# A new order for the first fifth of every engine's calls, and new PSUM banks, in a decoder-layer kernel

## The chip, the cores and the metric

The kernel runs on one core of one Trainium2 chip. Its metric is the device time of one execution in microseconds (us). TensorE (PE in the profile) multiplies matrices and writes into PSUM, which has 8 banks; VectorE (DVE), ScalarE (ACT) and GpSimd (POOL) work on what lies there or in SBUF; SyncE (SP) issues most of the DMA transfers. Each engine runs its own instructions strictly in the order in which they are written, and engines wait for each other by semaphores.

## The reference

One decoder layer over 16 sequences of 128 tokens with 128 features, in float32. Cut to what matters:

```
# self part, with residuals inside
x1 = x + min_gru(rmsnorm(x))                 # three 128x128 products, tanh, a scan over the tokens
x2 = x1 + sliding_attention(rmsnorm(x1))     # 16 heads of 8 features, causal within the 128 tokens
x3 = x2 + glu_ffn(rmsnorm(x2))               # silu(x Wgate^T) * (x Wup^T), 512 wide, then Wout
y1 = layernorm(x + x3)
# cross attention to a context of 128 tokens, one head
y2 = layernorm(y1 + softmax(y1 Wq^T (ctx Wk^T)^T / sqrt(128) + mask) (ctx Wv^T + bv))
# two of eight experts for each token, weighted by the softmax of the router
out = layernorm(y2 + sum_e p_e * (y2 Wi[e]) Wo[e])
```

## The kernel before

A tile is one sequence, 128 tokens by 128 features, so there are 16 tiles, and each goes through the same steps. Every step is a small function that takes the tile's number, such as `gru_turn(k)`. At the end of each engine's block stands a long list of calls, written out by hand, some hundreds on each engine: that list is the engine's order, and the tiles are interleaved in it. Nothing is scheduled at run time.

The steps of a tile, with the engine and the line of the profile: `gru_squares` and `gru_normalize` (ACT, L1626 and L1631, with a power on POOL between them, L464), `gru_turn` (PE transpose, L843), `gru_gates` (PE, L857), `gru_tanh` (ACT, three passes, L1656 to L1658), `gru_input`, `gru_scan` and `gru_out` on DVE; then `qkv_squares`, `qkv_normalize`, `qkv_turn`, `qk_project` (PE, L877) and `v_project` (L885). Queries and keys are split into three bf16 parts: `qk_high` and `qk_middle` (ACT, L1679 and L1684), `qk_rest_of` (DVE) and `qk_low` (POOL, L531). SP saves these parts to a scratch in DRAM (`parts_save`, L324 and L327) and reads them back, replicated, into `q_stack` and `k_stack` (`parts_stack`, six transfers, L343 and L344). `scores(k, n)` (PE, L898 and L900) makes a quarter of the scores, `maxima` (DVE, L2373) their row maxima, `max_split` (POOL, L512 to L518) splits those in three, `max_turn` (PE, L908) and `max_copy` (ACT, L1702) turn them, and `max_stack` (SP, L351) puts them beside the queries. `scores_turned` (PE, L920) makes the scores again with the maxima already taken off, `exponentials` (ACT, L1707) and `keep_causal` (POOL) follow, and `att_values` (PE, L931) multiplies by the values. Then come `ffn_gate`, `ffn_up` (L966) and `ffn_down` (L989), the cross attention (`xat_turn`, `xat_scores`, `xat_turn_probs`, `xat_copy_probs` on ACT at L1763, `xat_values` on PE at L1029, `xat_out` on DVE at L2442) and the experts (`moe_experts`, L1048; `moe_scale`, the passes that make `terms`, ACT L1786; `moe_mix`, DVE L2488). Weights are turned on PE by `w_gru` and its like (L774) and copied out by ACT or DVE (`w_gru` on DVE: L2295). `keep_busy` (L780) multiplies a tile of zeros.

PSUM banks are handed out by hand as well. Each fill of a bank by TensorE has a name and a number, the table `HOME` gives its bank, and `READER` names the semaphore that counts the reads of it. `bank_free` (L263) walks along TensorE's order, remembers who held a bank last, and makes the next fill wait for that holder's reader:

```
def bank_free(eng, fill, k):
    bank = HOME[fill][k]
    if bank in held:
        after(eng, *held[bank])
    held[bank] = READER[fill], k + 1
```

Of the kernel before, what the change touches and what calls it, by code (L numbers as in the profile page):

```python
# [5 lines left out]
P = 128  # L6
# [3 lines left out]
FF = 4  # L10
# [20 lines left out]
    "w_gru": "2",  # L31
    "gru_turn": "7455706504066707",
    "gru_gates": "7431366450220243",
    "ctx_turn": "6627551266212665",
    "gru_turn_back": "1360443042236564",
    "w_qkv": "7",
    "w_kq": "6",
    "w_ox": "4",
    "qkv_turn": "1477471341642702",
    "qk_project": "0475522332560402",  # L40
    "ctx_project": "5202401366532130",
    "v_project": "1510703113465040",
    "w_ei": "3",
    "w_ej": "6",
    "w_up": "4",
    "w_m0": "1",
    "w_gate": "2",
    "scores": "7375127346416464464006263177462347453702725737411561374136154741",
    "w_out": "1",
    "w_m1": "3",  # L50
    "max_turn": "0733676753272014",
    "probs": "1253375302654215141224305043056252132667606715514420064630475353",
    "att_values": "7115176432677644",
    "att_back": "2165553615073161",
    "att_turn": "7556512500323114",
    "att_project": "2150451511303176",
    "ffn_turn": "2311103401270355",
    "ffn_gate": "3135771537616652",
    "ffn_up": "2751004754337761",
    "ffn_down": "0456041034420435",  # L60
    "xat_turn": "4766266562723700",
    "xat_scores": "2701531432023504",
    "xat_turn_probs": "6211666161324675",
    "xat_values": "6764657031222315",
    "moe_turn": "7031353722563024",
    "moe_logits": "1046370767550127",
    "moe_experts_0": "4765762352145340",
    "moe_experts_1": "6230412652727353",
}
WEIGHTS = ("w_gru", "w_qkv", "w_kq", "w_ox", "w_ei", "w_ej", "w_up", "w_m0", "w_gate", "w_out", "w_m1")  # L70
# [63 lines left out]
def decoder_layer(nc, x, ctx, mask, w_mix, Wg, bg, Wv, bv, Wd, bd, w_attn, Wqkv, Wo, w_ffn, Wgate, Wup,  # L134
# [4 lines left out]
    with ExitStack() as stack:  # L139
# [116 lines left out]
        def after_all(eng, *waits):  # L256

            for name, n in waits:
                after(eng, name, n)

# [12 lines left out]
        def _(sp):  # L273
# [17 lines left out]
            load_x(0)  # L291
            load(raw[:, R_GRU, :], Wg, "w_in_a")
            load(raw[:, R_GRU + 2, :], Wd, "w_in_a")
            for n, v in enumerate((bg, bv, bd)):
                load_column(3 + n, v, "w_col_a")
            load_column(1, w_attn, "w_col_q")
            load_x(1)
            load_ctx(0)
            load(raw_xk[:], xWk, "w_in_x")
            load(raw_xq[:], xWq, "w_in_x")  # L300
            load(raw[:, R_XWV, :], xWv, "w_in_o")
            load(raw[:, R_WO, :], Wo, "w_in_o")
            load_x(2)
            load_column(2, w_ffn, "w_col_f")
            load(raw[:, R_GATE:R_GATE + FF, :], Wgate.rearrange("(n p) k -> p n k", p=P), "w_in_g")
            load(raw[:, R_UP:R_UP + FF, :], Wup.rearrange("(n p) k -> p n k", p=P), "w_in_u")
            load(raw[:, R_WI:R_WI + EXPERTS, :], Wi.rearrange("e d h -> d e h"), "w_in_e")
            load(wmo_sb[:], Wmo.rearrange("e h d -> h e d"), "w_in_m")
# [4 lines left out]
            def load_small():  # L313
                load(mask_sb[:], mask, "w_small")
                load(wr_sb[:], Wr, "w_small")
                load(xbv_sb[:], xbv.rearrange("(a n) -> a n", a=1).to_broadcast([P, P]), "w_small")
# [113 lines left out]
        def _(pool):  # L430
# [35 lines left out]
            def gru_power(k):  # L466
                b = k % 2
                power(ss[:, 0, b:b + 1], rs[:, 0, b:b + 1], "gru_ss", k, "gru_rs", "gru_xn")
# [2587 lines left out]
```

## Time and profile before

| | |
|---|---|
| median of 3 runs | 226.24 us (225.37 to 226.35) |
| profiled execution | 226.2 us, its span 224.2 us |
| busy of the span | PE 93%, weight loads (PEld) 77%, DVE 82%, ACT 77%, POOL 63% |
| chain that ended last | PE 57%, DVE 16%, ACT 9%, issue 7%, DMA 5%, SP's queue 4%, POOL 2% |

All times count from the start of the span. A row of a timeline says when an instruction, or a run of alike ones, started, how long it took, its engine and line, and in brackets how long the engine idled ahead of it and for whom. The granted clock of TensorE was 1.00, the upper of its two levels, in every stretch up to 212 us.

### The profile page before, as it was taken

To read this page: it belongs to the slowest core of one execution; us is meant where nothing else is said; L and a number is where in the kernel's file an instruction comes from. 1 tells how busy PE (TensorE), PEld (TensorE's weight loads), DVE (VectorE), ACT (ScalarE), POOL (GpSimd) and SP (SyncE) were. 2 spreads that over 40 slices of the span, in tenths; PEclk is the share of its full clock that TensorE was granted. 3 is DMA by queue.
4 is the path that set the end of the run, shared out by engine and by line. 5 is a ranking of instruction groups with operands and counts; after the bars stand their busy time and mean duration, and the time that the engine had idled before them with its cause. 6 is when DMAs were issued, how large, how long until landed. Compare 5 with 4: busy or idle time off the path is not lost.

```text
span 224.2 us, 6948 instructions
## 1 busy us (share of the span) xinstructions
PE 207.9 (93%) x2170; PEld 173.5 (77%) x2170; DVE 184.0 (82%) x667; ACT 172.2 (77%) x663; POOL 140.7 (63%) x302
## 2 busy tenths in 40 slices
PE   7889999999999999999999999999998999998840
PEld 3569988998988799799778988798795898874310
DVE  3673775479879799987998999989997897999984
ACT  4799987986898796889699889986677867646730
POOL 5454545637568765777468766974648847548452
PEclk9999999999999999999999999999999999999997
DMA  4998645575732424002300464434560000000001
GB/s 101 258 263 196 175 112 127 142 163 115 178 110 52 105 55 108 0 7 49 108 1 16 107 165 107 121 99 107 139 151 7 6 24 15 16 0 1 12 24 35
DMA packets 33715, 20.05 MB, mean 89 GB/s; under 512 B 20496, under 2 KB 31248, under 8 KB 33680
## 3 DMA queue, kind: packets, MB, share of 16 engines
q1 hardware_dynamic: 32992, 19.35, 34.6%
q8 instruction: 18, 0.29, 0.6%
q10 hardware_dynamic: 688, 0.26, 0.4%
q14 instruction: 17, 0.14, 0.2%
HBM read 14.16 MB, written 5.24 MB: 87 GB/s over the span
## 4 chain that ended last, share of the span: by engine, by line
PE 57%; DVE 16%; ACT 9%; issue 7%; DMA 5%; SPq 4%; POOL 2%; POOLq 0%; DVEq 0%; ACTq 0%
PE ps L966 8%; PE ps L931 5%; PE ps L843 5%; PE ps L1048 5%; PE ps L898 4%; PE ps L920 4%; PE ps L989 4%; DMA k_stack<-qk_scratch 3%; PE ps L877 3%; PE ps L857 3%; PE ps L900 2%; DVE acc L2488 2%; PE ps L780 2%; PE ps L1029 2%; SPq L343 2%
## 5 line engine op out<-in xcount | busy, mean ns | idle before, releaser
L2373 DVE TENSOR_REDUCE neg_max<-ps 128x4 f32<-128x512 f32 x64 | 43.1, 677 | 4.9 <-PE ps L900 4.6
L1707 ACT ACTIVATE probs<-ps 128x512 f32<-128x512 f32 x64 | 38.5, 607 | 4.2 <-PE ps L920 3.9
L464 POOL TENSOR_TENSOR lrs<-mv,neghalf 128x1 f32<-128x1 f32 x48 | 26.6, 555 | 23.9 <-DVE mv L2418 8.4
L464 POOL TENSOR_TENSOR rs<-ss,neghalf 128x1 f32<-128x1 f32 x48 | 27.2, 569 | 21.3 <-ACT junk L1626 21.0
L966 PE MATMUL ps<-xT,guT 128*128 128x128 f32 x256 | 34.0, 276 | 0.0
L1048 PE MATMUL ps<-w_moe,y2T 128*128 128x512 f32 x64 | 32.6, 599 | 0.4 <-ACT terms L1786 0.4
L966 PEld LDWEIGHTS ps<-xT,guT 128*128 128x128 f32 x256 | 31.2, 192 | 0.3
L524 POOL TENSOR_SCALAR_AFFINE_SELECT probs<-probs 128x600 f32<-128x600 f32 x32 | 24.3, 760 | 7.5 <-ACT probs L1707 7.2
L898 PE MATMUL ps<-k_stack,q_stack 125*128 125x128 bf16 x256 | 24.9, 219 | 1.2 <-DMA k_stack<-qk_scratch 1.0
L920 PE MATMUL ps<-q_stack,k_stack 128*128 128x128 bf16 x256 | 24.8, 219 | 0.0
L920 PEld LDWEIGHTS ps<-q_stack,k_stack 128*128 128x128 bf16 x256 | 18.9, 99 | 3.8 <-issue 2.3
L1786 ACT ACTIVATE terms<-ps,moe_c 128x128 f32<-128x128 f32 x64 | 18.3, 371 | 4.2 <-DVE moe_c L2483 4.0
L1631 ACT ACTIVATE xn<-x_all,rs 128x128 f32<-128x128 f32 x48 | 19.6, 412 | 2.2 <-POOL rs L464 1.9
L898 PEld LDWEIGHTS ps<-k_stack,q_stack 125*128 125x128 bf16 x256 | 18.1, 98 | 2.8 <-DMA k_stack<-qk_scratch 1.9
L900 PE MATMUL ps<-above,identb 128*128 128x296 bf16 x64 | 18.7, 292 | 0.0
L931 PE MATMUL ps<-probs,values 128*32 128x128 f32 x512 | 17.3, 275 | 0.1
L989 PE MATMUL ps<-outT,hidden 128*128 128x128 f32 x128 | 17.1, 277 | 0.1
L989 PEld LDWEIGHTS ps<-outT,hidden 128*128 128x128 f32 x128 | 15.8, 191 | 1.4 <-DVE hidden L2402 0.7
L1626 ACT ACTIVATE junk<-x_all 128x129 f32<-128x129 f32 x48 | 15.3, 321 | 1.8 <-DVE x_all L2361 0.6
L531 POOL TENSOR_TENSOR qk_parts<-qk_rest,qk_parts 128x256 bf16<-128x256 f32 x16 | 11.1, 694 | 7.0 <-ACT qk_parts L1684 6.9
L931 PEld LDWEIGHTS ps<-probs,values 128*32 128x32 f32 x512 | 13.1, 109 | 3.1 <-issue 1.5
L536 POOL TENSOR_TENSOR term_pairs<-terms 128x256 f32<-128x256 f32 x16 | 11.6, 728 | 4.7 <-ACT terms L1786 4.6
(156 smaller groups left out, 585.5 us busy)
## 6 DMA issues: line engine op xcount, KB each, us to landing
q_stack<-qk_scratch SPq DMA_DIRECT2D x48, 96.0 KB
k_stack<-qk_scratch SPq DMA_DIRECT2D x48, 96.0 KB
qk_scratch<-qk_parts SPq DMA_DIRECT2D x16, 192.0 KB, 2.7
ctx_sb<-in_ctx_dram SPq DMA_DIRECT2D x4, 256.0 KB, 3.7
qk_scratch<-qk_parts SPq DMA_DIRECT2D x16, 64.0 KB, 2.6
out_dram<-x_all SPq DMA_DIRECT2D x16, 64.0 KB, 1.6
x_all<-in_x_dram SPq DMA_DIRECT2D x2, 256.0 KB, 3.1
raw<-in_L_ffn_Wi_dram SPq DMA_DIRECT2D x1, 512.0 KB, 5.4
```

Source lines behind the costliest of these rows:

```text
L464: nc.gpsimd.tensor_tensor(dst, src, neghalf[:], ALU.pow).then_inc(S[rsd], 1)
L524: nc.gpsimd.affine_select(out=later, in_=later, compare_op=ALU.is_ge, fill=0.0, base=MROWS, pattern=[[0, 2 * QUARTER], [1, P - MROWS]], ch ...
L898: nc.tensor.matmul(home[:, h, :], q_stack[0:SROWS, r, QUARTER * n + h, :], k_stack[0:SROWS, r, QUARTER * n + h, :], start=(h == 0), stop=F ...
L900: nc.tensor.matmul(home[:, :, MROWS + 1:P], identb[:], above[:, :, MROWS + 1:P], start=False, stop=True).then_inc(S["max_scores_ps"], 1)
L920: last = nc.tensor.matmul(home[:, j, :], k_stack[:, r, h, :], q_stack[:, r, h, :], start=True, stop=True)
L931: last = nc.tensor.matmul(view("att_values", k)[COLS * j:COLS * j + COLS, r, :], values[:, b, t, QUARTER * r + j, :], probs[:, b, 2 * r + ...
L966: last = nc.tensor.matmul(view(fill, k)[:, n, :], guT[:, g, n * P:(n + 1) * P], xT[:, 1, b, :], start=True, stop=True)
L989: last = nc.tensor.matmul(view("ffn_down", k)[:, 0, :], hidden[:, b, n, :], outT[:, n, :], start=(n == 0), stop=(n == FF - 1))
L1048: nc.tensor.matmul(as_one(view(fill, k)), y2T[:, b, :], w_moe[:, 4 * n:4 * n + 4, :], start=True, stop=True).then_inc(S[("moe_m0_ps", "moe ...
L1631: nc.scalar.activation(xn[:, n, b, :], src, ACT.Copy, scale=rs[:, n, b:b + 1]).then_inc(S[done], 1)
L1707: nc.scalar.activation(probs[:, b, n, :, :], view("probs", 4 * k + n), ACT.Exp, scale=HD ** -0.5).then_inc(S["att_p"], 1)
L2373: nc.vector.tensor_reduce(neg_max[:, b, QUARTER * n:QUARTER * n + QUARTER], view("scores", 4 * k + n), AX_X, ALU.max, negate=True).then_in ...
```

## The change

The calls are the same. Up to about the first scores of tile 4, a fifth of the way, the lists of all five engines are written in another order; behind that, a few calls have changed places with a neighbour, and the rest of each list stays. Ahead of `att_values(2)` TensorE has done the same set of calls in both. `HOME` gives new banks to all fills of the whole program, in the early part and behind it; `WEIGHTS` lists the weight fills in their new order, and `keep_busy` writes to bank 7 in place of 0. Some waits go that another wait implies (TensorE's wait-only instructions fall from 381 to 319, POOL's from 131 to 33), and two come in on ACT, in `gru_squares` and `qk_middle`. SP's `load_small` is cut into three calls, which stand in three places. The code lies some 40 to 45 lines lower on PE, ACT and DVE, so L843 of before is L887 now.

```diff
 HOME = {
-    "gru_turn": "7455706504066707",
+    "gru_turn": "0212560350614420",
...
-    "scores": "7375127346416464464006263177462347453702725737411561374136154741",
+    "scores": "5257065124456427265560305440213100107632027426722260016030520004",
...
-    "xat_turn": "4766266562723700",
+    "xat_turn": "0451261602106333",
...
-    "moe_experts_0": "4765762352145340",
+    "moe_experts_0": "3723727365323312",
...
             parts_save(2)
+            load_mask()
             max_stack(0)
             parts_stack(2)
...
             parts_save(4)
+            load_ctx(3)
+            load_wr()
             max_stack(2)
             parts_stack(4)
-            load_ctx(3)
             parts_save(5)
-            load_small()
             max_stack(3)
+            load_xbv()
             parts_stack(5)
...
-                after_all(pool, (ready, k + 1), (used, k - 1))
...
             def att_values(k):
                 b = k % 2
-                after(pe, "max_v", k + 1)
                 after(pe, "att_kept", 2 * (k + 1))
...
+            gru_turn(0)
             w_gru()
-            gru_turn(0)
             gru_turn(1)
             gru_gates(0)
             gru_gates(1)
...
-            max_split(0)
-            qkv_power(5)
...
+            max_split(3)
             qk_low(5)
-            max_split(3)
```

Three places of the order follow. The first is the start of TensorE's list; `raw` holds weights as they are loaded, `xn` a normalised tile. Before:

```order
L780 MATMUL ps_0<-warm 128x512 x9
L774 MATMUL ps_2<-ident,raw 128x128 x3
L843 MATMUL ps_7<-ident,xn 128x128
L843 MATMUL ps_4<-ident,xn 128x128
L857 MATMUL ps_7<-xT,gruT 128x128 x3
L857 MATMUL ps_4<-xT,gruT 128x128 x3
L843 MATMUL ps_6<-ident,ctx_sb 128x128
L843 MATMUL ps_5<-ident,xn 128x128
```

and now:

```order
L824 MATMUL ps_7<-warm 128x512 x9
L887 MATMUL ps_0<-ident,xn 128x128
L818 MATMUL ps_1<-ident,raw 128x128 x3
L887 MATMUL ps_2<-ident,xn 128x128
L901 MATMUL ps_1<-xT,gruT 128x128 x3
L901 MATMUL ps_2<-xT,gruT 128x128 x3
L887 MATMUL ps_0<-ident,ctx_sb 128x128
L887 MATMUL ps_1<-ident,xn 128x128
```

The turn of tile 0 stands ahead of that of the GRU weights (`ident,raw` x3), whose DVE copy, `gruT`, the gates need.

The second is ScalarE's list around the normalisation of tile 1 ahead of its attention; `x1_all` marks the second normalisation, so `junk,ss<-x1_all` are its squares and `xn<-x1_all,rs` is `qkv_normalize(1)`. Before, from `ctx_copy_kv(0)` to `ctx_copy_kv(1)`:

```order
L1747 COPY ctx_kv<-ps_5 128x256
L1626 ACTIVATE junk,ss<-x1_all 128x129
L1742 COPY ctxT<-ps_2 128x128
L1656 ACTIVATE gru_t<-ps_1,half_b 128x128
L1657 ACTIVATE gru_t<-ps_1,cols 128x128
L1658 ACTIVATE gru_t<-ps_1,half_b 128x128
L1631 ACTIVATE xn<-x_all,rs 128x128
L1742 COPY ctxT<-ps_7 128x128
L1631 ACTIVATE xn<-x1_all,rs 128x128
L1747 COPY ctx_kv<-ps_2 128x256
```

and now, from `w_ox` to `gru_normalize(5)`:

```order
L1644 COPY oxT<-ps_1 128x256
L1665 ACTIVATE junk,ss<-x1_all 128x129
L1784 COPY ctxT<-ps_3 128x128
L1720 CAST qk_parts<-ps_7 128x2x128
L1665 ACTIVATE junk,ss<-x_all 128x129
L1669 ACTIVATE xn<-x1_all,rs 128x128
L1726 CAST qk_parts<-qk_rest 128x2x128
L1687 COPY xT<-ps_5 128x128
L1789 COPY ctx_kv<-ps_0 128x256
L1784 COPY ctxT<-ps_3 128x128
L1714 COPY qkv_xT<-ps_1 128x128
L1669 ACTIVATE xn<-x_all,rs 128x128
```

The tanh passes (`gru_t`) of tile 3 have left the stretch between the squares and the normalisation of tile 1; `qk_high(0)` (`qk_parts<-ps_7`) has come into it.

The third is TensorE's list near the end. The first row is `moe_experts(12, 0)`, the third `xat_turn(15)`, the fourth `xat_turn_probs(14)`, the fifth `xat_values(14)`. Before:

```order
L1048 MATMUL ps_5<-w_moe,y2T 128x512
L1048 MATMUL ps_2<-w_moe,y2T 128x512
L843 MATMUL ps_0<-ident,y1 128x128
L843 MATMUL ps_7<-ident,xat_p 128x128
L1029 MATMUL ps_1<-ctx_kv,xat_pT 128x128
L1018 MATMUL ps_4<-ctx_kv,y1T 128x128
```

and now:

```order
L1087 MATMUL ps_3<-w_moe,y2T 128x512
L1087 MATMUL ps_1<-w_moe,y2T 128x512
L887 MATMUL ps_3<-ident,y1 128x128
L887 MATMUL ps_5<-ident,xat_p 128x128
L1068 MATMUL ps_5<-ctx_kv,xat_pT 128x128
L1057 MATMUL ps_3<-ctx_kv,y1T 128x128
```

No instruction moved here; `xat_turn(15)` now writes to the bank that `moe_experts(12, 0)` fills two rows ahead of it.

## Rows read from the trace of the kernel before

**Rows 1.** The page's busy time, share of the span and instructions of each engine.

```profile
PE 207.9 (93%) x2170; PEld 173.5 (77%) x2170; DVE 184.0 (82%) x667; ACT 172.2 (77%) x663; POOL 140.7 (63%) x302
```

**Rows 2.** Stretches: length, then PE, PEld, DVE, ACT, POOL busy, clock, DMA share, GB/s.

```profile
10.00:40.00 30.00, 28.92 (x283) 25.26 (x282) 19.46 (x45) 27.39 (x113) 15.05 (x33) 1.00 0.70 180
40.00:60.00 20.00, 20.00 (x257) 18.66 (x256) 15.20 (x42) 16.37 (x58) 12.33 (x30) 1.00 0.66 152
60.00:200.00 140.00, 137.70 (x1555) 118.67 (x1554) 124.88 (x459) 111.70 (x427) 96.14 (x200) 1.00 0.27 68
200.00:212.00 12.00, 10.26 (x43) 5.64 (x43) 11.13 (x68) 7.96 (x36) 7.01 (x13) 1.00 0.02 6
```

**Rows 3.** Timeline of ACT, PE, DVE, 4.7 to 7 us: start, length, instruction, [idle before].

```profile
4.79 0.40 ACT L1631 ACTIVATE xn<-x_all,rs 128x128 f32<-128x128 f32 x1 [0.38 <-POOL rs L464]
...
5.05 0.85 PE L774 MATMUL ps<-ident,raw 128*128 128x128 f32 x3
5.69 0.64 PE L843 MATMUL ps<-ident,xn 128*128 128x128 f32 x2
6.02 0.62 DVE L2295 TENSOR_SCALAR gruT<-ps,cols 128x384 f32<-128x384 f32 x1 [1.96 <-PE ps L774]
...
6.69 0.71 PE L857 MATMUL ps<-xT,gruT 128*128 128x128 f32 x4 [0.36 <-DVE gruT L2295]
```

**Rows 4.** Timeline of ACT, 15 to 17.2 us.

```profile
15.40 0.26 ACT L1742 COPY ctxT<-ps 128x128 f32<-128x128 f32 x1
...
16.74 0.44 ACT L1631 ACTIVATE xn<-x_all,rs 128x128 f32<-128x128 f32 x1
```

**Rows 5.** Timeline of POOL, SP's queue and PE, 28 to 38 us.

```profile
28.18 0.68 POOL L464 TENSOR_TENSOR rs<-ss,neghalf 128x1 f32<-128x1 f32 x1 [0.69 <-ACT junk L1626]
28.82 0.19 POOL L512 CAST nm_parts<-neg_max 128x16 bf16<-128x16 f32 x1
...
30.59 0.86 SPq L351 DMA_DIRECT2D q_stack<-nmT  x1
31.56 0.38 SPq L343 DMA_DIRECT2D q_stack<-qk_scratch  x1
...
37.43 0.39 PE L898 MATMUL ps<-k_stack,q_stack 125*128 125x128 bf16 x4
```

**Rows 6.** Timeline of PE, 50 to 53.2 us: scores(4,0) and att_values(2).

```profile
50.76 0.40 PE L898 MATMUL ps<-k_stack,q_stack 125*128 125x128 bf16 x4
...
53.09 0.32 PE L931 MATMUL ps<-probs,values 128*32 128x128 f32 x4
```

**Rows 7.** Timeline, PE's fill and the last reader of its new bank, three pairs.

```profile
90.78 0.68 DVE L2373 TENSOR_REDUCE neg_max<-ps 128x4 f32<-128x512 f32 x1
91.33 0.39 PE L898 MATMUL ps<-k_stack,q_stack 125*128 125x128 bf16 x4
...
137.19 0.40 ACT L1658 ACTIVATE gru_t<-ps,half_b 128x128 f32<-128x128 f32 x1
137.21 0.33 PE L843 MATMUL ps<-ident,xn 128*128 128x128 f32 x1
...
141.37 0.68 DVE L2373 TENSOR_REDUCE neg_max<-ps 128x4 f32<-128x512 f32 x1
141.96 0.39 PE L920 MATMUL ps<-q_stack,k_stack 128*128 128x128 bf16 x4
```

**Rows 8.** Timeline of ACT, PE and DVE, 203 to 206 us.

```profile
203.41 1.14 ACT L1786 ACTIVATE terms<-ps,moe_c 128x128 f32<-128x128 f32 x4
204.07 0.27 PE L843 MATMUL ps<-ident,y 128*128 128x128 f32 x1
...
204.81 0.49 PE L1029 MATMUL ps<-ctx_kv,xat_pT 128*128 128x128 f32 x2 [0.35 <-ACT xat_pT L1763]
...
205.39 0.35 DVE L2442 SCALAR_TENSOR_TENSOR z<-ps,xat_l,y1b 128x128 f32<-128x128 f32 x1
```

More of the change, by code:

```diff
@@ L63 @@
[L63 to L66, printed above, removed]
-    "moe_experts_0": "4765762352145340",
-    "moe_experts_1": "6230412652727353",
+    "gru_turn": "0212560350614420",
+    "w_gru": "1",
+    "gru_gates": "1252071732437012",
+    "ctx_turn": "0335353666526761",
+    "w_qkv": "4",
+    "gru_turn_back": "2516411766014640",
+    "w_ox": "1",
+    "qkv_turn": "7150034401617242",
+    "w_kq": "4",
@@ new lines @@
+    "qk_project": "7705334113321102",
+    "w_gate": "4",
+    "ctx_project": "0626432415315162",
+    "w_up": "7",
+    "w_ei": "3",
+    "v_project": "1470127217741335",
+    "w_ej": "2",
+    "w_m0": "0",
+    "scores": "5257065124456257265560305440213100107632027426722260016030520004",
+    "w_m1": "5",
+    "w_out": "2",
+    "max_turn": "0423005621242530",
+    "probs": "2042176225541564154312367746307232126044060774422515053253061416",
+    "att_values": "6445331137743206",
+    "att_back": "1340326766121210",
@@ L301, in _, with load_wg @@
[L301 to L308, printed above, removed]
+            def load_wg():
+                load(raw[:, R_GRU, :], Wg, "w_in_a")
@@ L1108, in _ @@
             w_m1()
+            v_project(1)
+            v_project(2)
+            qkv_turn(3)
+            w_out()
+            max_turn(0)
+            qk_project(3)
+            gru_turn_back(5)
             ctx_project(6)
-            max_turn(0)
-            qkv_turn(3)
+            scores(1, 0)
             gru_turn(7)
+            scores(1, 1)
             ctx_project(7)
-            ctx_turn(8)
-            gru_turn(8)
-            scores(1, 0)
-            gru_turn_back(5)
-            ctx_turn(9)
@@ L1119, in _ @@
-            scores(1, 1)
-            qk_project(3)
+            qkv_turn(4)
             scores(1, 2)
+            scores(1, 3)
             scores_turned(0, 0)
             scores_turned(0, 1)
-            scores(1, 3)
-            qkv_turn(4)
-            v_project(2)
+            qk_project(4)
+            ctx_turn(8)
             scores_turned(0, 2)
+            scores_turned(0, 3)
+            gru_turn(8)
             v_project(3)
-            ctx_project(8)
+            gru_turn_back(6)
@@ L1834, in _ @@
-            qkv_copy(2)
-            qk_middle(1)
-            v_copy(0)
-            gru_tanh(4)
-            qk_high(2)
+            gru_normalize(6)
+            gru_tanh(4)
+            gru_normalize(7)
+            qkv_copy(2)
+            gru_squares(8)
+            qk_middle(1)
+            gru_copy(6)
+            qkv_squares(3)
+            ctx_copy(4)
+            w_gate()
+            qk_high(2)
+            ctx_copy_kv(2)
+            gru_tanh(5)
+            ctx_copy(5)
+            w_ej()
```

574 lines of the change are left out of this document (293 added, 281 removed).

## The prediction

> **What bounds the kernel now.** I read the busy times of the engines first. TensorE is busy for 207.9 us of the 224.2 us span, VectorE for 184.0, ScalarE for 172.2 [rows 1]. Such shares average over stretches with different limits, so the table by stretches comes next [rows 2]. From 10 to 40 us ScalarE works 27.39 of 30 us, TensorE 28.92, VectorE only 19.46: ScalarE, which carries normalisations, copies out of PSUM and the tanh of the first tiles, decides there which of them comes through first. From 40 to 60 TensorE has no idle time at all, 20.00 of 20.00; from 60 to 200 it has 2.3 us of idle in 140, with VectorE at 124.88 (89%). From 200 to 212 the roles turn: VectorE 11.13 of 12, TensorE 10.26. The chain of work that ended last tells the same, TensorE for most of it and VectorE in the tail.
>
> So time can be won in the first 40 us by giving TensorE its inputs sooner, and what is won must then survive 150 us in which each engine keeps its old order.
>
> **The change part by part.** The mark I use is the place where TensorE has done the same set of calls in both orders: just ahead of att_values(2), at 53.09 us before [rows 6].
>
> *The head loses.* Before, TensorE turned the GRU weights at 5.05 us, as it waited for the first normalised tile, and then turned tiles 0 and 1 (5.69) [rows 3]. Now the turn of tile 0 stands first. Its input, the normalised tile, ends at 4.79 + 0.40 = 5.19; with 0.06 for the hand-over and 0.21 for one of the three weight turns at that point's pace (0.64 / 3), the weight turns start near 5.47 instead of 5.05, so 0.42 later. VectorE's gruT (6.02) and the first gates (6.69) follow by the same 0.42; VectorE's rows_k copy, which stood first, now runs behind gruT and costs nothing, as VectorE is half idle there. ScalarE adds gru_squares(3) ahead of tanh(0); walking its rows, tile 0's parts of q and k come about 0.6 us late. Its first scores have 0.2 us to spare or lack 0.2: nothing, on TensorE.
>
> *ScalarE's order gains.* Between the squares of tile 1 and its qkv_normalize stood three tanh passes, a GRU normalisation and two context copies, from 15.40 to 16.74 [rows 4], 1.34 us; the second excerpt of the order shows that all but one copy have gone behind, and so have qk_middle(0) and a copy of keys and values that stood ahead of the squares (about 0.3 less, once those that came in front are put against them). The normalisation of tile 1 so comes about 1.6 us sooner. The same sum for tiles 2 and 3 gives 1.3 and 1.9, and by them qk_project(3) and qk_project(4) come some 2.8 sooner.
>
> *The chain through the row maxima gains.* Before, max_split(0) on GpSimd (28.82) stood behind a power of 0.68 us that itself started late, at 28.18; on SP the six issues of tile 2's stack (from 31.56) stood behind max_stack(0) (30.59), which waits for that split [rows 5]. Now the split goes first and its maxima are 0.8 to 1.0 sooner, so both come about 0.7 sooner, and so does scores(2,0), 37.43 before. From there the tiles follow: the scores of tile 3 1.3 us sooner, those of tile 4 (50.76 before) 1.6.
>
> *The sum at the mark.* TensorE's idle time from 10 to 40 is 1.08 us [rows 2]; if the head's 0.42 is lost and only that idle goes, 0.66 is won. If everything moves like tile 4's scores, 1.6 is. Walking TensorE's calls up to the mark in the new order with their durations from before, each held back by its input as above, I get there at 51.9: **-1.2 us**, between -0.6 and -1.6. I take 1.2 as TensorE's calls have slow members in that stretch (matmuls that stood behind a late weight load) which a better order shortens too.
>
> *Waits that are dropped, loads that move.* Most of the instructions that go on TensorE and GpSimd are waits alone. Each was already met by an older wait; none has an idle time of its own in the trace, so 0. SP's small loads are spread over three places, each ahead of a stack that waits for data anyhow: 0 as long as SP waits there, 0.4 us (one issue, as in [rows 5]) if not. qk_low(5) now stands behind max_split(3); the split's four steps push it about 1 us back, and tile 5's stack then lands about when its scores want it: 0, with 0.3 as the upper end.
>
> *The banks take back.* HOME is new for the whole program, while the order behind the mark is nearly the old one. So each fill can be set against the moment at which the last reader of its new bank was done in the trace of before. With the old HOME no fill misses that moment. With the new one nine fills between 91 and 142 us do: the first is scores(8,1), which starts at 91.33 while its bank's last maximum ends at 90.78 + 0.68 = 91.46, 0.13 late; the largest is qkv_turn(13), 137.21 against a tanh that ends at 137.19 + 0.40 = 137.59, 0.38 late; the last scores_turned(10,1), 141.96 against 141.37 + 0.68 = 142.05 [rows 7]. Together 1.6 us. How much of it stays can't be seen in the trace: nothing, if TensorE merely waits where it would have waited a little later (it idles 2.3 us from 60 to 200 as it is [rows 2]), all of it if each wait pushes the readers as well. I take **+0.4**, a quarter, since these readers are VectorE and ScalarE instructions in a backlog, which a later TensorE doesn't push back; ends 0 and +1.6.
>
> *One bank wait in the tail.* xat_turn(15) starts at 204.07, half a microsecond after moe_experts_0(12), whose bank it now shares. That bank is free when the four terms passes end, 203.41 + 1.14 = 204.55. Behind it on TensorE stands the turn of tile 14's probabilities, and then come ScalarE's copy, xat_values(14) (204.81) and VectorE's xat_out (205.39) [rows 8]. From there VectorE works almost without a gap, on the chain that ends last. So 204.55 - 204.07, **+0.5**, passes to the end; 0 if VectorE pulls other work forward, which its fixed order doesn't let it.
>
> Sum on the profiled execution (226.2 us, of which 2.0 lie around the span; the median is 226.24, the same): 226.2 - 1.2 + 0.4 + 0.5 = **225.9 us**.
>
> **The rivals.**
> - *The gain is kept whole.* VectorE, not TensorE, carries what lies behind the mark: a TensorE that waits for a bank then only uses up its slack, and the xat_turn(15) wait meets a VectorE that is still busy. For it: VectorE is the busier engine in the tail and 89% busy from 60 to 200; its own shift ahead of tile 4's maxima is about 1.5. Against: TensorE's 137.70 of 140 there, and the tail's step at 205.39, which waits for TensorE. Time 226.2 - 1.5 = 224.7. The Trainium skill ("Perfetto Trace Analysis", section "Identifying the Most-Contended Engine") says that the busy share of matmuls is a bad measure of TensorE, and to judge it by its weight loads; by that rule VectorE's 82% stands above the 77% of the weight loads [rows 1] and this rival would be the forecast. The windows without idle time on TensorE speak against it here.
> - *Slower: the banks cost what they miss.* Each of the nine waits pushes its readers too, since TensorE has no slack between 40 and 200, and the seam gains only its idle time: 226.2 - 0.6 + 1.6 + 0.5 = 227.7. It decides once the bank waits, with the tail's, exceed the gain at the mark by 1.1 us.
> - *Nothing arrives.* The front's gain is lost in SP's queue: stacks go out one issue after another, and if tile 5's or a later one's doesn't come sooner, the old time returns: 226.2. The row for it is the stack that waits behind max_stack [rows 5]; against it, the new order brings max_stack(0) forward itself.
>
> **How the numbers follow.** Forecast 225.9 has 0.43, the whole gain 0.32, the slower case 0.20, nothing 0.05. A measurement of this kernel can tell about 0.5%, 1.1 us: faster is below 225.1, slower above 227.4. The forecast and "nothing" lie within: 0.48 same, 0.32 faster, 0.20 slower. The forecast's own bounds are 226.2 - 1.6 = 224.6 and, with half of the waits that stay open, 226.2 - 0.6 + 0.8 + 0.5 = 226.9. The range goes to 224.2 (the whole gain with tile 4's 1.6, and 0.4 of the slow matmuls that go with it) and to 227.9 (the slower case with 0.2 for SP), which leaves out about 2 in 10.
>
> **What would show it.** In the profile after: the first gates near 7.1; scores(2,0) near 36.6; att_values(2) near 51.9, and TensorE's idle from 10 to 40 well under 1 us. Behind it, qkv_turn(13) with an idle time ahead of it, put down to a tanh, and xat_turn(15) with one put down to the terms pass. If att_values(2) is no sooner than 52.5, the walk through the head was wrong; if it is sooner by 1.2 and the end isn't, the nine waits decide; if VectorE's last idle times in the tail shrink by as much as TensorE's grow, the first rival was right.

## The result, and the profile after

The changed kernel takes 231.47 us (median of 4 runs, 231.0 to 232.2) against 226.05 of the kernel before (median of 4), a ratio of 1.0247 with an interval of 1.0206 to 1.0288: slower by 2.5%, where 225.9 was forecast and 227.9 was the upper end. The profiled execution took 232.2 us, its span is 230.4. (Ratios here leave disturbed runs out, so a median of all runs can stand higher than its ratio says.)

The page of the changed kernel, busy times and the chain of work that ended last, answers to [rows 1]:

```profile
PE 212.7 (92%) x2170; PEld 174.0 (76%) x2170; DVE 183.7 (80%) x667; ACT 173.4 (75%) x663; POOL 140.7 (61%) x302
...
PE 71%; DVE 7%; ACT 7%; DMA 5%; issue 4%; SPq 3%; POOL 1%; POOLq 0%; ACTq 0%; DVEq 0%
```

The other engines do the same work in the same time to about 1.2 us. TensorE makes the same 2170 matmuls, but is "busy" for 212.7 us instead of 207.9, and the chain runs through it for 71% instead of 57%. The matmuls are the same ones; something stretches them. The stretches, with the columns of [rows 2]:

```profile
10.00:40.00 30.00, 28.41 (x272) 24.70 (x271) 19.88 (x46) 26.99 (x110) 16.21 (x34) 1.00 0.68 176
40.00:60.00 20.00, 19.03 (x241) 17.34 (x240) 13.46 (x35) 15.33 (x55) 10.96 (x28) 1.00 0.55 137
60.00:200.00 140.00, 138.81 (x1545) 117.15 (x1545) 122.57 (x448) 112.44 (x424) 93.52 (x197) 1.00 0.29 71
200.00:212.00 12.00, 10.42 (x64) 7.49 (x62) 10.79 (x59) 6.45 (x28) 7.66 (x16) 1.00 0.01 3
...
220.00:224.00 4.00, 3.04 (x6) 0.79 (x5) 3.27 (x18) 1.48 (x7) 1.10 (x2) 0.59 0.09 27
```

From 10 to 40 TensorE makes 272 matmuls where it made 283, and is idle for longer: there is no gain there at all. From 60 to 200 it is idle for only 1.2 us (2.3 before) and still gets through 10 fewer matmuls. So there is a loss up to 60 us, which shows as idle time, and one behind it, which doesn't. Set against the starts in the trace of before, TensorE's calls are late by 2.26 us at att_values(2) (55.36), by 4.60 at xat_values(12) (197.12), by 5.17 at xat_turn(15), by 5.49 at the start of moe_experts(15, 0), and TensorE ends 6.38 later (223.04 against 216.66). xat_values(12) in the kernel before, then in the changed one:

```profile
192.52 0.39 PE L1029 MATMUL ps<-ctx_kv,xat_pT 128*128 128x128 f32 x2
...
197.12 0.39 PE L1068 MATMUL ps<-ctx_kv,xat_pT 128*128 128x128 f32 x2
```

**The head.** Timeline of the changed kernel, as in [rows 3]:

```profile
4.79 0.92 ACT L1669 ACTIVATE xn<-x_all,rs 128x128 f32<-128x128 f32 x2 [0.38 <-POOL rs L503]
...
5.34 0.45 PE L887 MATMUL ps<-ident,xn 128*128 128x128 f32 x1
5.58 0.54 PE L818 MATMUL ps<-ident,raw 128*128 128x128 f32 x3
...
7.01 0.79 PE L901 MATMUL ps<-xT,gruT 128*128 128x128 f32 x5 [0.77 <-DVE gruT L2337]
...
6.24 0.62 DVE L2337 TENSOR_SCALAR gruT<-ps,cols 128x384 f32<-128x384 f32 x1 [3.54 <-PE ps L818]
```

The gates start 0.32 late, near the 7.1 that was foretold.

**Tile 1's parts.** Around qkv_normalize(1), and then qk_high(1) (`qk_parts<-ps`), qk_rest_of(1) and qk_middle(1) (`qk_parts<-qk_rest`); ACT and DVE of the changed kernel:

```profile
15.39 0.40 ACT L1669 ACTIVATE xn<-x_all,rs 128x128 f32<-128x128 f32 x1
...
19.51 0.38 ACT L1720 CAST qk_parts<-ps 128x256 bf16<-128x256 f32 x1
...
21.57 0.43 ACT L1726 CAST qk_parts<-qk_rest 128x256 bf16<-128x256 f32 x1
...
20.42 0.68 DVE L2357 COPY q_stack<-rows_q 128x2048 bf16<-128x2048 bf16 x1
21.02 0.42 DVE L2408 TENSOR_TENSOR qk_rest<-ps,qk_parts 128x256 f32<-128x256 f32 x1
```

and the last three of these steps in the kernel before:

```profile
19.33 0.38 ACT L1679 CAST qk_parts<-ps 128x256 bf16<-128x256 f32 x1
...
20.66 0.41 ACT L1684 CAST qk_parts<-qk_rest 128x256 bf16<-128x256 f32 x1
...
19.74 0.42 DVE L2367 TENSOR_TENSOR qk_rest<-ps,qk_parts 128x256 f32<-128x256 f32 x1 [0.65 <-ACT qk_parts L1679]
```

The normalisation is 1.35 us sooner (15.39 against 16.74 [rows 4]), as ScalarE's list promised. Further along tile 1's chain nothing is left: qk_high(1) is 0.18 later, since tanh passes and copies now stand ahead of it; qk_rest_of(1) is 1.28 later, behind a copy of rows of 0.68 us on VectorE; qk_middle(1) is 0.91 later.

**The queue of SP.** POOL, SP's queue and PE of the changed kernel, as in [rows 5] and [rows 6]; L370 is max_stack, L346 a part of a save, L362 the first transfer of a stack, the loads of L271 are load_ctx(3) and load_wr:

```profile
29.14 0.20 POOL L557 CAST nm_parts<-neg_max 128x16 bf16<-128x16 f32 x1 [1.20 <-DVE neg_max L2414]
...
31.14 0.87 SPq L370 DMA_DIRECT2D q_stack<-nmT  x1
...
38.31 0.73 SPq L370 DMA_DIRECT2D q_stack<-nmT  x1
...
42.39 0.47 SPq L346 DMA_DIRECT2D qk_scratch<-qk_parts  x1
42.89 0.76 SPq L271 DMA_DIRECT2D ctx_sb<-in_ctx_dram  x1
43.70 0.98 SPq L271 DMA_DIRECT2D wr_sb<-in_L_ffn_Wr_dram  x1
44.72 0.74 SPq L370 DMA_DIRECT2D q_stack<-nmT  x1
46.91 0.33 SPq L362 DMA_DIRECT2D q_stack<-qk_scratch  x1
...
37.99 0.38 PE L942 MATMUL ps<-k_stack,q_stack 125*128 125x128 bf16 x4
...
52.52 0.40 PE L942 MATMUL ps<-k_stack,q_stack 125*128 125x128 bf16 x4 [0.52 <-DMA k_stack<-qk_scratch]
...
55.36 0.86 PE L974 MATMUL ps<-probs,values 128*32 128x128 f32 x24
```

and the longest pieces of its chain of waits in that stretch:

```profile
42.39 4.51 DMA qk_scratch<-qk_parts
49.28 3.20 DMA k_stack<-qk_scratch
```

max_split(0) now stands first, but starts 0.31 later, because the last of its maxima ends 0.81 later (29.07 against 28.26). From there SP hands the lateness on: max_stack(1) goes out at 38.31 (36.95 before), so the save of tile 4's parts behind it ends its issue late, takes 4.51 us to land with a load of the context right behind it, and the stack of tile 4, which needs it, can only start at 46.91 (44.97 before, right behind max_stack(2)). scores(4,0) waits for that stack: 52.52 against 50.76.

**Bank waits.** Two of them in the changed kernel, ACT first, then PE: att_project(3) at 74.52, whose bank the exponentials at 73.76 read last, and qkv_turn(13), whose bank the tanh at 141.21 reads:

```profile
73.76 0.62 ACT L1749 ACTIVATE probs<-ps 128x512 f32<-128x512 f32 x1
...
141.21 0.40 ACT L1698 ACTIVATE gru_t<-ps,half_b 128x128 f32<-128x128 f32 x1
...
73.59 1.05 PE L1029 MATMUL ps<-outT,hidden 128*128 128x128 f32 x8
74.52 0.46 PE L997 MATMUL ps<-oxT,att_oT 128*128 128x128 f32 x2
...
141.75 0.30 PE L887 MATMUL ps<-ident,xn 128*128 128x128 f32 x1 [0.34 <-ACT gru_t L1698]
```

Both fills start 0.14 us after the end of the reader (74.38 and 141.61). The first shows no idle time, as the eight matmuls ahead of it still drain; the row of the fill is only a little longer (0.46 for a pair that takes 0.38 elsewhere). That is how waits hide in "busy". Each fill's start set against the end of its bank's last reader, from 55 to 200 us: in the trace of before 17 fills start within 0.165 us of it, in the trace after 72. Of these 72, 41 start between 0.142 and 0.148 us after that end (8 of the 17 before), as the two above do, which points to a wait that was just released; only 5 of the 72 have more than 0.02 us of idle time ahead of them.

**The tail.** ACT and PE of the changed kernel, as in [rows 8]:

```profile
207.95 1.14 ACT L1828 ACTIVATE terms<-ps,moe_c 128x128 f32<-128x128 f32 x4
...
209.24 0.30 PE L887 MATMUL ps<-ident,y 128*128 128x128 f32 x1 [0.47 <-ACT terms L1828]
...
219.00 0.33 PE L887 MATMUL ps<-ident,y 128*128 128x128 f32 x1 [1.43 <-DVE y L2386]
...
219.99 3.06 PE L1087 MATMUL ps<-w_moe,y2T 128*128 128x512 f32 x4
```

xat_turn(15) waits for the terms as foretold. The last four expert matmuls take 3.06 us, where 1.96 was enough before (from 214.70). The granted clock is 1.00 up to 220 us and 0.59 from 220 to 224, between its two levels of 2.4 and 1.2 GHz; this kernel's last matmuls, behind an idle time of 1.43 us, reach into that stretch. In the trace of before the clock falls there too (0.67 from 220 to 224), but TensorE was done at 216.66. So 1.1 of the 4.8 us more "busy" time are the lower clock.

### The profile page after: what moved, and what is told of

It reads as the page before. It is cut to its first block, busy times and chain, and to the rows that moved or that the text cites. A ratio compares the mean times of both kernels' runs of the same rounds, so it can differ in the third digit from the quotient of the medians.

```text
span 230.4 us, 6791 instructions
## 1 busy us (share of the span) xinstructions
PE 212.7 (92%) x2170; PEld 174.0 (76%) x2170; DVE 183.7 (80%) x667; ACT 173.4 (75%) x663; POOL 140.7 (61%) x302
## 4 chain that ended last, share of the span: by engine, by line
PE 71%; DVE 7%; ACT 7%; DMA 5%; issue 4%; SPq 3%; POOL 1%; POOLq 0%; ACTq 0%; DVEq 0%
PE ps L1008 11%; PE ps L1087 10%; PE ps L887 7%; PE ps L1029 6%; PE ps L974 5%; PE ps L942 5%; PE ps L964 5%; PE ps L901 3%; DMA k_stack<-qk_scratch 3%; PE ps L944 3%; PE ps L921 2%; DMA qk_scratch<-qk_parts 2%; PE ps L824 2%; PE ps L997 2%; PE ps L1068 2%
## 5 line engine op out<-in xcount | busy, mean ns | idle before, releaser
L1749 ACT ACTIVATE probs<-ps 128x512 f32<-128x512 f32 x64 | 37.9, 604 | 5.0 <-PE ps L964 4.8
L1087 PE MATMUL ps<-w_moe,y2T 128*128 128x512 f32 x64 | 33.8, 620 | 0.0
L964 PE MATMUL ps<-q_stack,k_stack 128*128 128x128 bf16 x256 | 24.1, 219 | 0.1
L964 PEld LDWEIGHTS ps<-q_stack,k_stack 128*128 128x128 bf16 x256 | 18.0, 99 | 4.6 <-issue 2.2
L1029 PE MATMUL ps<-outT,hidden 128*128 128x128 f32 x128 | 17.2, 277 | 0.0
```

The costliest lines, as they stand in the source:

```text
L964: last = nc.tensor.matmul(home[:, j, :], k_stack[:, r, h, :], q_stack[:, r, h, :], start=True, stop=True)
L1029: last = nc.tensor.matmul(view("ffn_down", k)[:, 0, :], hidden[:, b, n, :], outT[:, n, :], start=(n == 0), stop=(n == FF - 1))
L1087: nc.tensor.matmul(as_one(view(fill, k)), y2T[:, b, :], w_moe[:, 4 * n:4 * n + 4, :], start=True, stop=True).then_inc(S[("moe_m0_ps", "moe ...
L1749: nc.scalar.activation(probs[:, b, n, :, :], view("probs", 4 * k + n), ACT.Exp, scale=HD ** -0.5).then_inc(S["att_p"], 1)
```

## The experiments

Two kinds of edits return below. *Spread banks*: every fill gets the bank whose last reader has been done for longest, by the times of a trace. *Implied waits out* ("few waits"): a wait is left out if other waits on the way already imply it. A program's instructions that only wait number 767 in the kernel before and 610 in the changed one.

**Banks or orders?** First the changed kernel with its own banks up to att_values(2) and spread banks behind (all data waits written out, as the bank waits no longer imply them), and the reverse, the orders of before with the changed kernel's banks behind that call:

```
# after_spread_banks (orders of after)        # before_new_banks_late (orders of before)
-    "gru_turn": "0212560350614420",          -    "gru_turn": "7455706504066707",
+    "gru_turn": "0212560353214011",          +    "gru_turn": "7455706500614420",
...                                           ...
```

> The changed kernel with all its orders, but behind att_values(2) every fill of TensorE gets the bank that has been free for the longest time; the waits on data that the bank waits had implied are written out. Bank theory: at the mark the time stays late by 2.3 us, behind it the losses of about 2.5 us up to 147 us and the 0.6 us at xat_turn(15) go, so 228 to 228.8 us. Rival, order theory: the late start at the mark shifts engines against each other and the late losses follow from it whatever the banks: 231 to 231.5 us.

> The kernel before with all its orders, and the changed kernel's banks for the fills behind att_values(2) alone. Bank theory: nothing changes up to the mark, and behind it come 2.5 us and, at xat_turn(15), 0.5 us: about 229 us. Order theory: the banks cost only what shows as an idle time, under 0.5 us: 226 to 226.6 us.

Measured: 229.12 us (ratio 1.0141 [1.0085, 1.0197]) and 232.92 (1.0278 [1.0216, 1.034]). The first comes close to the bank theory's 228 to 228.8. On the old orders, and with as many waits as in the kernel before (767), the new banks alone cost 6 us, as much as the whole change; the expectation of about 229 was far too low. In that trace TensorE is 0.79 us late at att_values(2), though nothing has changed up to there, so that much two executions can differ by; and 4.83 at xat_values(12). Not all of the 6 us are waits for banks: the last four expert matmuls take 3.66 us in place of 1.96, at a granted clock of 0.57 from 220 to 224 us:

```profile
220.00:224.00 4.00, 3.87 (x6) 1.30 (x6) 3.27 (x19) 0.65 (x4) 1.29 (x3) 0.57 0.06 16
```

(The excerpt of the change has two digits of the new `scores` row wrong: it begins with 52570651244562572.)

**SP's loads.** The changed kernel with the context load and the small loads back in their old places:

```diff
             parts_save(4)
-            load_ctx(3)
-            load_wr()
             max_stack(2)
             parts_stack(4)
+            load_ctx(3)
             parts_save(5)
-            max_stack(3)
+            load_mask()
+            load_wr()
             load_xbv()
+            max_stack(3)
```

> The changed kernel with SP's four moved loads put back where they stood before (context load 3 behind the stack of tile 4, the three small ones ahead of max_stack(3)). Load theory: the stack of tile 3, whose landing took 6.4 us (5.2 before) as the 256 KB context load went out into it, lands about 1.2 us sooner, the save of tile 4 too; TensorE's stalls ahead of scores(3,0) (0.45 us) and scores(4,0) (0.52 us) go, and 0.5 to 1.0 us are won: 230.5 to 231.0 us. Rival: the stacks are late because max_stack(1) is late in SP's queue, and nothing changes: 231.5 us.

Measured: 232.54 (1.0287 [1.0227, 1.0347]), no gain. Without the load behind it the save of tile 4 still holds the stack up (42.65 to 46.58, 3.9 us), as max_stack(1) was late (38.59). What the load does to the save isn't shown: over the traces of the new orders with the load behind it, the save takes 2.9 to 4.5 us to land, on the old orders, without it, 2.1 to 4.2.

**Spread banks on the old orders.** The kernel before with every fill spread and all data waits written out:

```diff
-    "scores": "7375127346416464464006263177462347453702725737411561374136154741",
+    "scores": "7276215247413050231251725747755225202763360464732013261742342525",
...
             def ffn_gate(k):
+                after(pe, "ffn_xT", k + 1)
```

> The kernel before with all its orders, and for every fill the bank that has been free for the longest time; the waits that banks had implied are written out. Bank theory: 32 fills of the kernel before started within 0.16 us of the last read of their bank; they stop waiting, and 0.3 to 1.0 us are won: 225.0 to 225.7 us. Order theory: nothing, 226.0 us.

Measured: 228.14 (1.005 [1.002, 1.0079]), a little slower, though now 1 fill in place of 17 starts just behind its reader. So taking those 17 away won nothing, and something in this kernel cost 1 us; what differs beside the banks is its waits, 842 instructions that only wait in place of 767.

**Which fills pay?** On the orders of before with the new banks behind att_values(2), either the 24 fills that miss their release are moved to free banks, or the 160 that come up to 0.4 us behind it. The edit is again in HOME alone, but for the data waits, which both write out (826 and 830 instructions that only wait).

> The kernel before with its own orders and the changed kernel's banks behind att_values(2) (which took 232.9), but the 24 fills that by the trace of before come ahead of their bank's release moved to a bank that is long free; 76 fills are left that come less than 0.2 us behind the release. Forecast's theory: only a fill that misses the release pays, so the time falls to that of before, 226 to 227. Rival: a bank that was freed less than about 0.15 us ago makes TensorE wait too; then most of the loss stays, 229.5 to 232.

> The counterpart: the same banks behind att_values(2), but the 160 fills that by the trace of before come 0 to 0.4 us behind the release are moved to banks that are longer free, and 16 of those that miss the release are left (8 more came right by the moves). Forecast's theory: the misses are what costs, so the time stays at 231 to 233. Rival (near releases cost): most of the loss goes, 227 to 229.

Measured: 231.8 (1.0278 [1.0197, 1.0358]) and 231.35 (1.024 [1.0184, 1.0297]). Neither half carries the loss: with either gone, most of it stays. The first run bore out the rival, the second the forecast's theory, so neither theory holds for both. By the traces 56 fills still start within 0.165 us of a release in the first and 25 in the second (61 with all new banks, 1 with spread ones). From att_values(2) to xat_values(12), ahead of the lower clock, the lateness grows by 4.0 us with all new banks, 3.3 without the misses and 2.6 without the near ones, one profile each: so the near ones, which the forecast put at nothing, cost as well. That a wait that goes brings TensorE sooner to the next would explain why so much stays, but isn't shown.

**The waits that were dropped.** The changed kernel with every data wait that it had dropped written out, once with its own banks and once with the early banks spread as well as the late ones:

```diff
             def gru_power(k):
+                after(pool, "gru_xn", k - 1)
...
             def ffn_gate(k):
+                after(pe, "ffn_xT", k + 1)
```

> The changed kernel with its own orders and banks; only every data wait that it had dropped (because another wait implies it) is written out again. Theory: a wait that is met already costs nothing, in either direction, so 231.5 us as the changed kernel, within 1 us. Rival: the waits that went hold up an engine's run of instructions in a way that the trace doesn't show as idle time, and then the time moves by more than 1 us.

> The changed kernel with all data waits written out, and every fill of the whole program, the early ones too, in the bank that has been free longest. With the banks spread only behind att_values(2) it took 229.1. Theory: the early banks wait for their readers as the late ones do (in the changed kernel some thirty fills ahead of 53 us start within 0.165 us of the release), so tile 0's first scores come sooner than 25.1 and att_values(2) stands at 53 to 53.5 instead of 53.9; time 227.5 to 228.5. Rival: the early loss is that of the orders alone (tile 0's calls behind those of tiles 3 to 5, weights ahead of the first scores): att_values(2) stays near 53.9 and the time at 229.

Measured: 234.25 (1.0387 [1.0301, 1.0474]) and 230.87 (1.0209 [1.0127, 1.0291]). The first moved by 2.8 us (1.4% by the ratios, between 0.4 and 2.4) with 211 more instructions that only wait, which speaks against met waits that are free. In the second the time came out above both expectations, but att_values(2) stands at 53.95, where it stood with the late banks alone spread (53.87), as its rival said, though the fills ahead of 53 us that start within 0.165 us of a release fell from 40 to 18: the early banks aren't what makes the mark late. Orders and banks have to be compared with the waits alike, which the next four do:

```diff
         def after(eng, name, n):
-            if n > 0:
-                eng.wait_ge(S[name], n)
+            if n > waited.get((id(eng), name), 0):
+                waited[id(eng), name] = n
+                if n not in IMPLIED[eng.engine.value].get(name, ()):
+                    eng.wait_ge(S[name], n)
```

> The kernel before, its orders and banks unchanged; every wait that other waits imply is left out on all engines, so that 250 instructions are left that only wait, in place of 767 (PE 116 of 381, DVE 36 of 116, ACT 38 of 92, POOL 13 of 131, SP the same 47). The last runs gave 234.25 us with 821 such instructions on the changed kernel's orders and banks against 231.47 with 610. Theory now: a wait that is met still takes its engine's time, so this one is faster than before, 223 to 225. Rival (the prediction's): a met wait costs nothing, 226.0 within 0.7, and the 2.8 us between those two came from the runs' own spread.

> The changed kernel, its orders and banks unchanged, in the same form: 250 instructions that only wait in place of 610 (PE 107 of 319, DVE 36 of 116). If a met wait costs time: 229 to 230.5. If not: 231.5. Against before_few_waits it shows what orders and banks together cost when the number of waits is the same.

> The orders of before, every fill in the bank that has been free longest, and the same few waits (277 that only wait). Spread banks alone had given 228.1, with 823 such waits. If it was the waits that made that run slower than before, this one comes to the time of before_few_waits or up to 1 us under it; if spread banks themselves cost (other than by waits), it stays 1 to 2 us above.

> The changed kernel's orders, every fill in the bank that has been free longest, and the same few waits (271 that only wait). If the new banks are what made the change slow, it comes within 1 us of before_spread_few_waits (what is left is the new orders' own cost at att_values(2), 0.8 us and up), near 225 to 226. If the new orders lose by themselves, it stays 3 us or more above before_spread_few_waits.

A fifth, with the orders of before and the new banks behind att_values(2), came with the next group:

> before_few_waits (224.4, orders of before) with the changed kernel's banks behind att_values(2). With the old number of waits this cost 6 us (232.9 against 226.9). Theory: the banks by themselves make most of the loss, 228.5 to 230.5. Rival: with few waits each bank wait is cheaper, as between after_few_waits and after_spread_few_waits (2.0 us): 226 to 227.

| orders | banks | only waiting | median, us | ratio to before |
|---|---|---|---|---|
| before | own | 250 | 224.42 | 0.9917 [0.989, 0.9945] |
| before | spread | 277 | 224.43 | 0.9923 [0.9894, 0.9952] |
| before | new behind att_values(2) | 239 | 228.86 | 1.0141 [1.0112, 1.017] |
| after | own | 240 | 229.88 | 1.0121 [1.0066, 1.0176] |
| after | spread | 271 | 227.83 | 1.0044 [1.0006, 1.0081] |

Read down the table by its ratios, as each stands against the kernel before in its own round: new banks on the old orders cost 2.2% or 5.1 us (4.2 to 6.0), new orders with spread banks 1.2% or 2.7 (1.7 to 3.8), both together, the early banks included, 2.0% or 4.6 (3.2 to 6.0). Each is a loss of its own, and they don't add. Why they don't isn't shown; it is not that fewer fills come close to a release, which are 72 in the changed kernel and 71 in the third row. The first row, 1.9 us under the kernel before by its ratio, is the best kernel of the study along with the second. The page's busy times of the first and the third:

```profile
PE 206.9 (93%) x2170; PEld 172.9 (78%) x2170; DVE 183.0 (82%) x667; ACT 172.0 (77%) x663; POOL 140.5 (63%) x302
```

```profile
PE 209.8 (93%) x2170; PEld 172.7 (76%) x2170; DVE 184.0 (81%) x667; ACT 172.1 (76%) x663; POOL 140.0 (62%) x302
```

and qkv_turn(13) in the third, with the tanh ahead of it:

```profile
139.07 0.40 ACT L1845 ACTIVATE gru_t<-ps,half_b 128x128 f32<-128x128 f32 x1
...
139.52 0.33 PE L1015 MATMUL ps<-ident,xn 128*128 128x128 f32 x1 [0.36 <-ACT gru_t L1845]
```

The busy time alone grows by 2.9 us with the banks, for the same matmuls, of which the last four take 1.96 us in both, and the wait of the forecast is there on the old orders too. The Trainium skill ("Perfetto Trace Analysis", section "Matmuls") has independent matmul groups rotate through different PSUM banks, so that the evacuation of one overlaps the next. The table agrees with it: the new banks, which come back to a bank just as it is read (71 fills within 0.165 us, 19 with the old ones), cost 2.2%. It also shows where the gain ends: the old banks, rotated enough, gain nothing from more (0.9923 against 0.9917).

**Where do the orders lose?** On the changed orders with spread banks and few waits, one suspect was undone at a time, and the banks spread anew for each:

```diff
# after_maxima1_first, VectorE
-            gru_input(6)
             gru_out(5)
-            gru_scan(6)
             maxima(1, 1)
             maxima(1, 2)
             maxima(1, 3)
+            gru_input(6)
+            gru_scan(6)
# after_tile0_first, ScalarE (and qkv_turn(0), scores(0, 0) forward on TensorE)
+            ctx_copy(0)
+            gru_normalize(3)
+            qkv_squares(0)
             gru_squares(4)
...
+            qkv_normalize(0)
             gru_tanh(2)
```

> after_spread_few_waits (227.8) with one thing of VectorE's order undone: gru_input(6) and gru_scan(6), 0.87 us together, go behind the four maxima of tile 1 instead of ahead of three of them. Theory: max_stack(1), late by 0.8 to 1.4 us in the changed orders, holds up everything behind it in SP's queue (parts_stack(3), parts_save(4), parts_stack(4)), and so scores(4,0), where the gain of the orders so far is lost; then max_stack(1) comes about 0.9 sooner, scores(4,0) 0.5 to 0.9 sooner, and the time falls to 226.9 to 227.3. Rival: stack(4) is set by its own transfer or by tile 4's parts, and the time stays at 227.8.

> after_spread_few_waits (227.8) with tile 0 brought forward: on ScalarE its squares, normalisation, copy and parts stand ahead of the squares of tiles 4 to 6 again, on TensorE qkv_turn(0) ahead of gru_turn_back(1), and w_ej and w_m0 behind scores(0,0). Theory: scores(0,0) comes 0.8 us sooner or more (from 25.0 to 26.5 in the runs so far to 24.3), and if the whole chain of stacks hangs on it the time falls to 226.5 to 227. Rival: the later chain sets the mark anyway, and the time stays at 227.8 though scores(0,0) is sooner.

> Both edits together. If the two lateness causes add: 225.5 to 226.5. If one chain sets the mark, no better than the better of the two. If the orders lose by something else: 227.8.

Measured: 226.57 (1.0035 [1.0006, 1.0064]), 228.62 (1.0045 [1.0011, 1.0079]) and 227.51 (1.0053 [1.0019, 1.0087]), against 1.0044 [1.0006, 1.0081] without either. No ratio differs from it: inconclusive for the time, and neither theory is borne out. The traces show what became of the first. Its maxima come sooner (tile 1's last three are one run from 33.64 to 35.55), and max_split(1) 1.2 us sooner, but max_stack(1) only 0.4, no more than tile 0's first scores come sooner in this trace (26.11 against 26.52): max_turn(1) stands at the same place of TensorE's list, behind other calls. The first scores of tiles 0 and 1 in the trace with both edits:

```profile
24.51 0.38 PE L1109 MATMUL ps<-k_stack,q_stack 125*128 125x128 bf16 x4 [0.44 <-DMA k_stack<-qk_scratch]
```

```profile
32.50 0.39 PE L1109 MATMUL ps<-k_stack,q_stack 125*128 125x128 bf16 x4
```

Tile 0's are near the old time (24.30; 25.22 in the trace with the edit of tile 0 alone), tile 1's are still 1.4 late (31.09 before), and att_values(2) 1.55. What stays open is which of the remaining calls hold tile 1; several do in turn.

**Whose waits cost?** The kernel before with implied waits out on TensorE alone (381 only-waiting instructions become 116), and on VectorE, ScalarE and GpSimd alone (339 become 87).

> The kernel before, orders and banks unchanged; implied waits left out on TensorE alone (381 instructions that only wait become 116), the other engines' waits as they were. All engines together gave 0.9917. Theory: TensorE is busy all through, so its waits are what costs: 0.992 to 0.994. Rival: TensorE's sequencer runs ahead of the matmuls and hides a met wait; the gain came from the other engines: 0.998 to 1.000.

> The counterpart: implied waits left out on VectorE (116 to 36), ScalarE (92 to 38) and GpSimd (131 to 13) alone, TensorE's as they were. Theory (TensorE's waits cost): 0.998 to 1.000. Rival (the others' waits cost, since their hand-overs stand in the chains between engines): 0.992 to 0.994.

Measured: 0.9953 [0.9927, 0.9979] and 0.9948 [0.9925, 0.9971]. Neither theory: both halves bring about 1.1 us, 4 to 5 ns for each wait left out. Their sum, 1.0%, agrees within the intervals with the 0.8% of all engines.

## Why the prediction was wrong, step by step

- *The head loses 0.42 at the gates, nothing at the first scores.* The first half came (0.32), though its 0.64 / 3 took the row of the two tiles' turns for that of the three weight turns (0.85). The second failed: scores(0,0) starts 0.98 late, as tile 0's copies and parts come 1.0 to 1.2 us late instead of 0.6, and w_ej and w_m0 now stand ahead of it.
- *ScalarE's order gains.* Right in size for the step that was walked (1.35 of 1.6), wrong in where the walk ended. The sum was carried over from qkv_normalize to qk_project; qk_project(3) and (4) are 1.45 sooner, not 2.8, and tile 1's parts are later than before, held by VectorE's own new order.
- *The chain through the row maxima gains 0.7.* Failed. The split had been brought forward past a power, but it waited for maxima that hang on the late first scores, and max_stack(0) is 0.55 later. scores(2,0) came at 37.99 instead of 36.6, and TensorE's idle time from 10 to 40 us rose to 1.59 instead of falling well under 1.
- *The sum at the mark, -1.2.* The first of the two terms that failed: +2.26 in the profile, the other way. The text named this outcome as "the walk through the head was wrong". Seven profiles with the new orders have the mark between 0.55 and 2.57 late, none early. Ten with the old orders have it at 53.09 to 53.88, the profile of before at their early end, so up to 0.8 of the 2.26 may be the spread of executions. The rival "Nothing arrives" had the mechanism, stacks that go out one behind another in SP's queue, and it was given 0.05. Which calls of the new order make the mark late stays open, as the runs that undid two suspects show.
- *Waits that are dropped, loads that move: 0.* Right for the loads, by the run that put them back. Wrong for the waits, in the change's favour: 157 instructions fewer at the 3.6 ns that 517 fewer brought on the kernel before (1.9 us by the ratio) are some 0.6 us, an estimate.
- *The banks take back 0.4.* The other failed term. Nine fills were counted that miss the reader's end, and a quarter of their 1.6 us kept. On the old orders these banks cost 5 to 6 us, the lower clock at the end included where it falls. Four things were wrong. The count: set against the trace of before by the forecast's own criterion, 23 fills behind the mark miss, by 3.1 us in all, besides xat_turn(15); 16 of the 23 lie between 91 and 142 us, and the largest, 0.40, is qkv_turn(7) at 58.92. The limit: a fill needs the bank 0.05 to 0.15 us ahead of its start, not at its start. With it the number: 72 fills in the trace after. And the argument that a late TensorE doesn't push its readers: in the trace of before_new_less_near TensorE, VectorE, ScalarE and GpSimd are all late by 0.9 us from 73 to 76 us, against the spread banks, so the waits push the readers too. In the changed kernel 2.3 us come in from att_values(2) to xat_values(12). That the late mark hides part of the loss there is likely, but not shown: with the same orders and banks and all waits written out, the mark is 0.95 late and 4.6 us come in.
- *One bank wait in the tail, +0.5.* Right: 0.57 more lateness between xat_values(12) and xat_turn(15), with the idle time put down to the terms, and 0.57 again with the new banks on the old orders.
- *Not in the sum:* the lower clock at the end, 1.1 us on the last four expert matmuls, of which 0.9 falls on the last two.

So 226.2 + 2.3 (the mark) + 2.3 (to xat_values(12)) + 0.6 (to xat_turn(15)) + 0.3 (to the last two expert matmuls) + 0.9 (to TensorE's end) comes to 232.6 on TensorE's path, against 232.2 measured. These are differences of two profiles; they say where the time came in, not what each cause costs by itself. The rival "the banks cost what they miss" (227.7) had the sign and the way in which waits pass on, but kept the gain at the mark and the nine fills. The rival "the gain is kept whole" rested on VectorE as the limit; VectorE's share fell to 80% while TensorE's chain grew to 71%, so here the windows without idle time were the better guide.

## What to carry to other kernels

When banks or buffers are handed out anew, set every fill against the end of its last reader and count all that come within 0.2 us of it, not only those that miss: here a table with 17 to 19 fills within 0.165 us lost nothing against spread banks, and one with 61 to 72 lost several us. Follow a call that is moved forward through all its consumers, on every engine and in the DMA queue, to the work that the bound engine waits for; a gain at the first step says nothing. And leave out waits that others imply before anything finer: it was the only edit here that beat the kernel before.

## What the hardware showed that was not expected

- A fill that waits for a bank starts 0.05 to 0.15 us after the reader's row ends, and the wait often shows no idle time, only as longer rows: 2.9 us more "busy" time for the same 2170 matmuls on the old orders with few waits.
- A wait that is already met costs 4 to 5 ns on the kernel before, on TensorE as on the rest (265 fewer for 0.47%, 252 fewer for 0.52%); on the changed kernel, between 610 and 240 of them, 1.3% or 7.7 ns each, with an interval of 3.5 to 12. The Trainium skill ("VectorE: DVE Perf Modes", section "The DRAIN you can't avoid") measured that a semaphore after each of eight copies costs nothing extra. No run here takes the signalling apart; the price above is that of instructions that only wait.
- Losses in a chain of waits overlap: by the ratios 5.1 us by banks and 2.7 by orders make 4.6 together, and removing either half of the bank waits left most of the loss.
- The last four expert matmuls take 1.96 us in 11 of the 20 profiles and 2.7 to 3.7 in the other 9, in which the granted clock falls to its lower level while they run; one of these has the old orders, spread banks and few waits (3.33, with TensorE's end at 215.78). Ahead of the fall in the changed kernel TensorE was busy for 2.13 of the 4 us from 216 to 220.
